# A graph network kernel on one core: counted chunks multiplied in twenty even portions, first gathered rows used later, six-node degree windows

## The chip, the cores and the metric

The kernel runs on one core of one Trainium2 chip. Its engines are TensorE (PE for matrix multiplies, PEld for its weight loads), VectorE (DVE), ScalarE (ACT), GpSimd (POOL) and SyncE (SP), which here only starts DMAs. The metric is device microseconds (us) of one execution; lower is better.

## What is computed

6,250 nodes carry 128 features, 206,250 edges are sorted by their destination. A graph convolution comes first: layer norm, linear layer, batch norm, then a sum over edges weighted by degrees. Then a perceptron takes the node, the sum of the edge features of its edges, and one global vector.

```python
h = jnp.maximum(_layernorm(x, axis=-1), 0.0)
H = h @ W.T + b;  H = (H - mu) * rsqrt(var + EPS) * gamma + beta      # batch norm over the nodes
deg_hat = 1.0 + segment_sum(ones, dst);  dinv = rsqrt(deg_hat)
out = segment_sum(H[src] * (dinv[src] * dinv[dst])[:, None], dst) + H * (dinv * dinv)[:, None]
x = x + relu(out)
h = jnp.maximum(_layernorm(x, axis=-1), 0.0)
agg = segment_sum(edge_attr_128, dst)
m = relu(concat([h, agg, u[0]]) @ W1 + b1);  m = relu(m @ W2 + b2);  x = x + m @ W3 + b3
```

## The kernel before

The edges are cut into 3 blocks of 27 chunks (S = 27, CC = 81). A chunk is 4 groups of 5 tiles of 128 edges, so 20 tiles (CT). The kernel runs in stages, each an `nc.Block` whose end all engines await.

**Preparation** (lines 244 to 574). SP loads `dst`, `x`, `src` and the weights (`raw_d`, `xs`, `raw_s`, `w_raw`, `cols`). VectorE finds the smallest and largest destination of each tile and group (`tile_min`, `lim`), makes offsets inside a tile (`drow`) and inside a group (`grow`), and TensorE turns those rows into columns through the two banks `turn` (`turn_rows`). VectorE saves five such turns (`rel`, `drel`), ScalarE three (`lo_int`, `index`). TensorE then works out the node number of each slot into `ps_slot` (lines 498 to 509). VectorE takes `bn_stats` of 49 blocks of `x`, and with the ScalarE root of the variance these give the layer norm. After that a pipeline of 13 pieces of four blocks runs: ScalarE normalises (`h_ring`), TensorE transposes (`turn_h`), ScalarE copies (`ht_ring`), TensorE multiplies (`apply_linear`), ScalarE saves into `acc` (line 456). Beside it degrees are counted: `make_hot` compares `rel` with 32 node offsets for 9 chunks at once (9 batches), `count` sums it with 45 one-column matmuls a batch. `make_low` and `make_blocks` then make one-hot numbers of the nodes, and `place_degrees` multiplies them. VectorE at last splits `src` into a low and a high part (lines 417 to 420).

**Rows** (lines 579 to 665). Each of 13 pieces is scaled (ACT, `scaled`), transposed (PE, `ps_rows`), multiplied by the root degree (DVE, `row_ring`), stored by DMA to `scaled_h_table` and kept as a high and low part in `table_sb` (ACT line 619, DVE line 637). The rings have two buffers. A small block follows (lines 723 to 734) in which POOL makes the constants `iota_lo` and `iota_key` and half of `acc` is cleared by POOL, half by DVE.

**Main loop** (lines 781 to 1063): 27 steps, in each two counted chunks of the first and last block and one gathered chunk of the middle one. A counted chunk `d` is treated without gathers: VectorE makes one-hot `lo_hot` and `key_hot` for four tiles at once (a quad, two buffers), TensorE multiplies them tile by tile into `ps_counts` (`build`; a pair of tiles has one of two banks), ScalarE copies each pair into `counts_sb`, and TensorE multiplies the finished chunk with 49 blocks of `table_sb` (`multiply`). The 49 multiplies of chunk `d-1` lie between the builds of chunk `d`, beginning at its fifth tile. For the gathered chunk, POOL issues 20 indirect DMAs a step (540 in all, 128 rows each), four to a buffer, four buffers: group n waits for `rows_used` of group n-4. TensorE sums gathered rows (`sum_rows`) and the edge features (`sum_attr`) by one-hot matrices; where in the 20 pairs of a step they stand is written in `SUMS`. `place_sums` and `place_product` turn a result into its window, VectorE adds it to `acc` (`add`, line 931).

**Perceptron** (lines 1066 to 1323): again in 13 pieces, over all engines.

## Time and profile before

| | us |
|---|---|
| runs of before: median (lowest to highest of 3) | 1000.69 (999.41 to 1001.79) |
| the profiled execution: its time | 999.84 |
| its span, first to last instruction | 998.1 |
| preparation, to VectorE's last instruction | 0 to 119.6 |
| rows, then constants and cleared sums | 121.2 to 147.4, 148.5 to 156.0 |
| main loop, first gather to last placed product | 163.5 to 909.9 |
| perceptron | 910.9 to the end |

PE is busy for 82% of the span, POOL for 63%, DVE for 59%, ACT for 53%. The part of the profile by slices of the span shows the stages: PE is at 8 or 9 tenths in the main loop alone. POOL's busy time leaves out what its instructions take to be issued, so a POOL that never rests shows less than full. An idle time in a row stands in brackets with what ended it; "issue" is a time in which nothing that the profile shows was awaited.

### The profile page before, as it was taken

What the parts mean: (1) busy time and instruction counts of PE and PEld (TensorE: products, weight loads), DVE (VectorE), ACT (ScalarE), POOL (GpSimd) and SP (SyncE); (2) the same over time, 40 slices, a digit from 0 to 9 for tenths busy, and PEclk for the clock granted to TensorE, in tenths of its full rate; (3) what the DMA queues carried; (4) which work ended last, traced back from release to release, by engine and by line L of the source; (5) the groups of instructions that cost most, each with busy time, mean ns of one, the idle gap of its engine ahead of it and who ended that gap; (6) DMA issues with size and microseconds to landing.
All of it is one profiled execution on the core that took longest, in us unless ns stands there. A gap on an engine that the chain in (4) does not pass through costs nothing. (4 is left out here: it accounts for less than half of the span.)

```text
span 998.1 us, 23249 instructions
## 1 busy us (share of the span) xinstructions
PE 821.4 (82%) x9338; PEld 666.1 (67%) x9338; DVE 587.2 (59%) x1266; ACT 529.6 (53%) x949; POOL 624.0 (63%) x592
## 2 busy tenths in 40 slices
PE   0795152799899899989989989998999899997487
PEld 0663131588687788868878868887888788885245
DVE  5985865365566465546646655555555456552944
ACT  0383061355556456546646655554556455553685
POOL 2000116777777777777777777777777777772514
PEclk9987555799999899999999999999999899998989
DMA  7000044466666566646646665666666566644003
GB/s 186 12 2 1 2 129 140 144 203 207 206 200 196 174 209 207 209 154 210 207 157 207 207 206 165 202 206 197 198 197 198 167 196 200 206 152 123 23 22 108
DMA packets 83735, 158.04 MB, mean 158 GB/s; under 512 B 11558, under 2 KB 31332, under 8 KB 83628
## 3 DMA queue, kind: packets, MB, share of 16 engines
q1 hardware_dynamic: 66348, 121.11, 36.6%
q0 software_dynamic: 17280, 35.42, 12.6%
q8 instruction: 77, 1.26, 0.5%
q14 instruction: 30, 0.25, 0.1%
HBM read 150.08 MB, written 6.41 MB: 157 GB/s over the span
## 5 line engine op out<-in xcount | busy, mean ns | idle before, releaser
L811 POOL DMA_INDIRECT gathered<-scaled_h_table,index x540 | 568.0, 1052 | 171.7 <-issue 162.1
L823 ACT CAST counts_sb<-ps_counts 128x588 fp32r<-128x588 f32 x540 | 393.0, 730 | 337.8 <-PE ps_counts L982 330.3
L997 PE MATMUL ps_product<-table_sb,counts_sb 128*120 128x256 f32 x2646 | 480.4, 318 | 0.0
L997 PEld LDWEIGHTS ps_product<-table_sb,counts_sb 128*120 128x120 f32 x2646 | 395.1, 190 | 0.4 <-ACT counts_sb L823 0.3
L982 PE MATMUL ps_counts<-key_hot,lo_hot 128*128 128x294 bf16 x1080 | 305.5, 309 | 49.7 <-ACT counts_sb L823 30.5
L881 DVE TENSOR_TENSOR key_hot<-key,iota_key 128x1176 bf16<-128x1176 f16 x270 | 206.6, 765 | 0.0
L876 DVE TENSOR_TENSOR lo_hot<-src_lo,iota_lo 128x512 bf16<-128x512 f16 x270 | 115.0, 426 | 142.8 <-PE ps_counts L982 142.8
L982 PEld LDWEIGHTS ps_counts<-key_hot,lo_hot 128*128 128x128 bf16 x1080 | 105.9, 103 | 135.1 <-ACT counts_sb L823 58.7
L931 DVE TENSOR_TENSOR acc<-acc,ps_product 128x96 f32 (+1 forms) x135 | 36.5, 270 | 135.6 <-PE ps_product L1045 134.1
L1015 PE MATMUL ps_sums<-attr,attr_hot 128*32 128x128 f32 x2160 | 71.7, 279 | 2.2 <-DMA attr<-in_edge_attr_dram 2.2
L1029 PE MATMUL ps_sums<-gathered,rows_hot 128*32 128x128 f32 x1080 | 49.1, 285 | 27.3 <-DMA gathered<-scaled_h_table,index 27.3
L1015 PEld LDWEIGHTS ps_sums<-attr,attr_hot 128*32 128x32 f32 x2160 | 57.0, 111 | 10.6 <-issue 3.2
L589 POOL MEMSET acc<- 128x6346 f32 x1 | 5.4, 5387 | 88.2 <-issue 88.2
L1029 PEld LDWEIGHTS ps_sums<-gathered,rows_hot 128*32 128x32 f32 x1080 | 24.2, 109 | 41.2 <-DMA gathered<-scaled_h_table,index 29.4
L915 DVE TENSOR_TENSOR product<-ps_product,product_low 120x128 f32<-120x128 f32 x54 | 15.5, 288 | 53.5 <-ACT product_low L832 53.5
L890 DVE TENSOR_TENSOR attr_hot<-rel,iota_w 128x640 f32<-128x640 int16 x54 | 44.2, 819 | 0.9 <-PEq L756 0.9
L1165 POOL TENSOR_TENSOR x_ring<-xs,b_rows 128x512 f32<-128x512 f32 (+1 forms) x13 | 15.7, 1211 | 38.5 <-DVE y_ring L1221 33.7
L1045 PE MATMUL ps_product<-place_hot,sums_sb 128*128 128x96 f32 x216 | 36.6, 273 | 0.0
L1015 PE MATMUL ps_sums<-attr,rows_hot 128*32 128x128 f32 x1080 | 35.1, 275 | 0.0
L1045 PEld LDWEIGHTS ps_product<-place_hot,sums_sb 128*128 128x128 f32 x216 | 32.6, 200 | 0.1
L1015 PEld LDWEIGHTS ps_sums<-attr,rows_hot 128*32 128x32 f32 x1080 | 27.8, 110 | 3.9
L149 DVE TENSOR_TENSOR deg_hot<-rel,iota_deg 128x5760 bf16<-128x5760 int16 x9 | 28.2, 3147 | 2.5 <-PE ps_low L181 2.5
(194 smaller groups left out, 700.7 us busy)
## 6 DMA issues: line engine op xcount, KB each, us to landing
attr<-in_edge_attr_dram SPq DMA_DIRECT2D x80, 1280.0 KB
gathered<-scaled_h_table,index POOLq DMA_INDIRECT x540
scaled_h_table<-row_ring SPq DMA_DIRECT2D x12, 256.0 KB, 2.3
xs<-in_x_dram SPq DMA_DIRECT2D x12, 256.0 KB, 5.3
out_dram<-y_ring SPq DMA_DIRECT2D x12, 256.0 KB, 2.3
attr<-in_edge_attr_dram SPq DMA_DIRECT2D x1, 640.0 KB
attr<-in_edge_attr_dram SPq DMA_DIRECT2D x2, 320.0 KB
raw_d<-in_dst_dram SPq DMA_DIRECT2D x1, 540.0 KB
```

The source lines that it names most:

```text
L149: v.tensor_tensor(hot[b % 2][:], offsets.unsqueeze(2).to_broadcast(whole), iota_deg[:].unsqueeze(1).to_broadcast(whole), ALU.is_equal).the ...
L811: pool.indirect_dma_start(gathered[:, n % GATHERS, g, :], None, table, bass.IndirectOffsetOnAxis(ap=index[:, s * CG + g, t:t + 1], axis=0) ...
L823: act.copy(counts_sb[d % 2][:, :, 2 * k * WT:(2 * k + 2) * WT] .rearrange("p h (t n) -> p t h n", n=WT), ps_counts[n % 2][:, :, 0:KEYS].re ...
L876: v.tensor_tensor(lo_hot[:, n % 2], src_lo[:, tiles].rearrange("p (b c) -> p b c", c=2).unsqueeze(2) .to_broadcast(whole), iota_lo[:].unsq ...
L881: v.tensor_tensor(key_hot[:, n % 2], key[:, tiles].rearrange("p (b c) -> p b c", c=2).unsqueeze(2) .to_broadcast(whole), iota_key[:].unsqu ...
L890: return v.tensor_tensor(target[:], offsets.unsqueeze(2).to_broadcast(whole), iota_w[:].unsqueeze(1).to_broadcast(whole), ALU.is_equal)
L931: v.tensor_tensor(win, win, new, ALU.add).then_inc(added, 1)
L982: pe.matmul(ps_counts[n // 2 % 2][:, c, 0:KEYS], lo_hot[:, b, half, :, c], key_hot[:, b, half, :, c], start=True, stop=True).then_inc(buil ...
L997: ins = pe.matmul(ps_product[d % 2][0:CP, 0:2 * P], counts_sb[d % 2][:, h, :], table_sb[:, h, :, :].rearrange("p a f -> p (a f)"), start=( ...
L1015: ins = pe.matmul(ps_sums[g * W:(g + 1) * W, 1, 0:P], hot[:, g * GT + t, :], attr[:, (a * CG + g) % ATTRS, t * P:(t + 1) * P], start=(t == ...
L1029: ins = pe.matmul(ps_sums[g * W:(g + 1) * W, 0, 0:P], rows_hot[:, g * GT + t, :], gathered[:, n % GATHERS, g, :], start=(t == 0), stop=(t ...
L1045: ins = pe.matmul(ps_product[place_bank(n)][:, first:first + WC], sums_sb[:, k, :], place_hot[:, n % 2, :], start=True, stop=True)
```

## The change

Main loop: the 49 multiplies of a counted chunk are cut into 20 portions instead of 16, and they begin at the third tile of the next chunk (LAG = 2) and end at the second tile of the one after it. The places of sums and joins move by a pair or so. In the first step the gathered rows are used later (`FIRST_SUMS`). Preparation: degrees are counted over windows of six nodes per tile (`drel`, WT) instead of 32 per group, with one matmul a chunk instead of five; one-hot arrays have chunks as their innermost index; ScalarE saves all turns, eleven instead of eight; `src` is split before the turn, by VectorE on rows and POOL's casts; POOL makes `by_slot`, `by_count` and `by_dense`; `x` comes in four parts; the chunk limits (`chunk_row`, `chunks_ok`) are computed after the layer norm statistics; most batch norm statistics come after the degrees. Rows: three buffers for two, and POOL clears `acc` there. The block of constants between rows and main loop is gone; the constants are made in the preparation. Core of the diff:

```diff
         def make_hot(v, b):
-            whole = [P, DB, W, CT]
-            offsets = flat(rel)[:, b * DB * CT:(b + 1) * DB * CT].rearrange("p (c k) -> p c k", k=CT)
+            whole = [P, DB, WT, CT]
+            first = b * DB if b * DB < DN else b * DB - DN
+            offsets = (flat(drel, 2) if b * DB < DN else flat(drel_last, 1))[:, first * CT:(first + DB) * CT]\
+                .rearrange("p (c k) -> p c k", k=CT)
...
         def make_low(v, r):
-            whole = [P, S, P]
-            v.tensor_tensor(low_hot[:, r], node_low[:, r * S:(r + 1) * S].unsqueeze(2).to_broadcast(whole),
-                            iota_lo_deg[:].unsqueeze(1).to_broadcast(whole), ALU.is_equal)
+            if r >= 2:
+                v.wait_ge(placed_deg, r - 1)
+            whole = [CP, P, S]
+            return v.tensor_tensor(low_hot[r % 2][:], node_low[:, r * S:(r + 1) * S].unsqueeze(1).to_broadcast(whole),
+                                   iota_node[:], ALU.is_equal)
...
+        def finish_degrees(v, link, ps_tally):
+            make_low(v, 0)
+            make_low(v, 1)
+            make_blocks(v, 0)
+            make_blocks(v, 1)
+            link(make_blocks(v, 2))
             v.wait_ge(counted, BATCHES)
+            link(v.tensor_copy(tally[:], ps_tally[0:CP, 0:CC]))
+            weigh_blocks(v, 0)
+            weigh_blocks(v, 1)
+            link(make_low(v, 2))
+            weigh_blocks(v, 2)
...
-                for t in range(GT):
-                    ins = pe.matmul(ps_tally[:, k:k + 1], by_tile[:, t, :], ones_col[:], start=(t == 0),
-                                    stop=(t == GT - 1))
+                ins = pe.matmul(ps_tally[0:CP, k:k + 1], hot[b % 2][:, c].rearrange("p n t -> p (n t)"), ones_col[:],
+                                start=True, stop=True)
...
+                            (dense_row, [[0, CT], [1, WT]], 0), (iota_node, [[1, P], [0, S]], 0),
+                            (iota_lo, [[1, P], [0, 2]], 0), (iota_key, [[1, KEYS], [0, 2]], 1)):
...
                     pool.wait_ge(src_in, 16 * ROW_LOADS)
-                    pool.tensor_copy(src_f[:], raw_s[:]).then_inc(src_cast, 1)
+                    pool.tensor_copy(raw_s[:, 1, :].bitcast(F32), raw_s[:, 1, :]).then_inc(lows_ok, 1)
+                    pool.wait_ge(split, 1)
+                    pool.tensor_copy(lo_row[:], lo_row[:].bitcast(I32)).then_inc(lows_ok, 1)
+                    pool.tensor_scalar(hi_row[:], hi_row[:].bitcast(I32), float(WT), 1.0, ALU.mult, ALU.add)\
+                        .then_inc(lows_ok, 1)
...
+                    for k in range(X_PARTS):
+                        v.wait_ge(x_in[k], 16)
+                        for b in range(k * XB, (k + 1) * XB):
+                            v.bn_stats(stats[:, b, :], xs[:, b, :])
+                        if k == X_PARTS - 2:
+                            v.wait_ge(src_in, 16 * ROW_LOADS)
...
+                            ins.then_inc(split, 1)
...
+                    layer_norm_stats(v, link, stats, mean, var, rstd, shift, var_ok, root_ok, norm_ok)
                     v.wait_ge(rows_t, 1)
                     v.tensor_reduce(chunk_row[:, 0, :], ps_low[0:1, 0:R * GB].rearrange("a (c g) -> a c g", g=CG),
...
-                    for k in range(SRC_TURNS):
-                        save_src(k)
+                    for k in range(TURNS):
+                        save_turn(k)
...
-                    pe.wait_ge(lims, 2)
+                    pe.wait_ge(by_ok, 1)
                     pe.wait_ge(chunks_ok, 1)
...
+                    for b in range(2, BATCHES):
                         make_hot(v, b)
+                        if b >= 5:
+                            bn_part(b - 5)
+                    finish_degrees(v, link, ps_low)
+                    for c in range(BATCHES - 5, CHUNKS):
                         ins = bn_part(c)
...
+        ROWS = 3
...
                     pool.memset(acc[:, 1, :], 0.0)
+                    pool.memset(acc[:, 0, NB * P:], 0.0)
+                    for c in range(CHUNKS):
+                        pool.wait_ge(scaled_ok, c + 1)
+                        pool.memset(h_t[:, c * NC:c * NC + width(c) * P], 0.0)
...
-            with nc.Block() as block:
-                @block.gpsimd
-                def _(pool):
-                    pool.iota(iota_lo[:], [[1, P], [0, 2]], base=0, channel_multiplier=0,
-                              allow_small_or_imprecise_dtypes=True)
...
-        FIRST_PART = 4
-        PART = {q: range(NB * (q - FIRST_PART) // (CT - FIRST_PART), NB * (q + 1 - FIRST_PART) // (CT - FIRST_PART))
-                for q in range(FIRST_PART, CT)}
+        LAG = 2
+        PART = [range(NB * j // CT, NB * (j + 1) // CT) for j in range(CT)]
...
+        FIRST_SUMS = {2: SUMS[2], 9: SUMS[9], 14: [(3, 0), (3, 1)], 16: SUMS[16], 17: [(3, 2)], 19: [(3, 3), (3, 4)]}
...
                                         build(d, q)
-                                        if d >= 1 and q in PART:
-                                            multiply(d - 1, PART[q])
-                                    for what, t in SUMS.get(p, ()):
+                                        k = d - 1 if q >= LAG else d - 2
+                                        if k >= 0:
+                                            multiply(k, PART[(q - LAG) % CT])
+                                    for what, t in (SUMS if s else FIRST_SUMS).get(p, ()):
...
+                            for q in range(LAG):
+                                multiply(DN - 2, PART[CT - LAG + q])
                             multiply(DN - 1, range(NB))
```

## Rows read from the trace of the kernel before

**Rows 1.** Page, costliest groups: operation, count, busy us, mean ns, idle before and its releaser

```profile
L811 POOL DMA_INDIRECT gathered<-scaled_h_table,index x540 | 568.0, 1052 | 171.7 <-issue 162.1
L881 DVE TENSOR_TENSOR key_hot<-key,iota_key 128x1176 bf16<-128x1176 f16 x270 | 206.6, 765 | 0.0
L149 DVE TENSOR_TENSOR deg_hot<-rel,iota_deg 128x5760 bf16<-128x5760 int16 x9 | 28.2, 3147 | 2.5 <-PE ps_low L181 2.5
```

**Rows 2.** Timeline of POOL in the main loop: start us, duration us, instruction

```profile
163.46 1.12 POOL L811 DMA_INDIRECT gathered<-scaled_h_table,index  x1 [7.48 <-POOLq L756]
...
504.07 1.61 POOL L811 DMA_INDIRECT gathered<-scaled_h_table,index  x1 [0.30 <-issue]
...
510.15 0.94 POOL L811 DMA_INDIRECT gathered<-scaled_h_table,index  x1 [0.30 <-issue]
...
894.76 0.95 POOL L811 DMA_INDIRECT gathered<-scaled_h_table,index  x1 [0.30 <-issue]
```

**Rows 3.** Timeline of TensorE and VectorE in the main loop

```profile
483.87 0.71 PE L982 MATMUL ps_counts<-key_hot,lo_hot 128*128 128x294 bf16 x4
485.13 0.30 PE L982 MATMUL ps_counts<-key_hot,lo_hot 128*128 128x294 bf16 x1 [0.55 <-ACT counts_sb L823]
...
504.10 0.76 DVE L881 TENSOR_TENSOR key_hot<-key,iota_key 128x1176 bf16<-128x1176 f16 x1
...
509.52 0.71 PE L982 MATMUL ps_counts<-key_hot,lo_hot 128*128 128x294 bf16 x4
...
516.31 0.43 PE L1029 MATMUL ps_sums<-gathered,rows_hot 128*32 128x128 f32 x8 [2.99 <-DMA gathered<-scaled_h_table,index]
...
901.09 6.01 PE L997 MATMUL ps_product<-table_sb,counts_sb 128*120 128x256 f32 x49
```

**Rows 4.** Timeline of the preparation up to the first transposed piece

```profile
12.44 0.83 DVE L310 CAST edge_f<-raw_d 108x1280 f32<-108x1280 int32 x1 [11.19 <-DMA raw_d<-in_dst_dram]
...
31.27 1.78 POOL L297 CAST src_f<-raw_s 108x1920 f32<-108x1920 int32 x1 [23.86 <-DMA raw_s<-in_src_dram]
...
33.93 9.52 DVE L377 BATCH_NORM_STATS2 stats<-acc 128x6 f32<-128x128 f32 x49
...
35.44 1.16 ACT L429 CAST index<-turn 128x540 int32<-128x540 f32 x1
...
36.46 0.50 PE L498 MATMUL ps_slot<-of_chunk,by_slot 108*128 108x27 f32 x2
...
45.12 0.60 PE L509 MATMUL ps_slot<-ones_row,dense_row 1*120 1x27 f32 x2
...
47.57 1.08 PE L520 MATMUL turn<-ident,h_ring 128*128 128x128 f32 x4 [1.85 <-ACT h_ring L444]
```

**Rows 5.** Timeline of the rest of the preparation

```profile
54.47 0.69 ACT L456 ACTIVATE acc<-turn,cols 128x512 f32<-128x512 f32 x1
...
57.06 0.69 ACT L456 ACTIVATE acc<-turn,cols 128x512 f32<-128x512 f32 x1
...
94.30 0.93 ACT L456 ACTIVATE acc<-turn,cols 128x512 f32<-128x512 f32 x2 [0.48 <-PE turn L528]
...
95.63 11.08 DVE L161 TENSOR_TENSOR low_hot<-node_low,iota_lo_deg 128x3456 f16<-128x3456 f16 x3
...
110.73 1.31 PE L189 MATMUL ps_high<-block_hot,low_hot 128*128 128x49 f16 x27 [16.25 <-DVE block_hot L172]
...
119.41 0.20 DVE L422 TENSOR_TENSOR dinv<-dinv,ps_high 128x49 f32<-128x49 f32 x1
```

**Rows 6.** Stretches: from:to, length, busy by engine, granted TensorE clock, DMA share, GB/s

```profile
60.00:70.00 10.00, 9.20 (x147) 7.13 (x145) 10.00 (x7) 8.26 (x18) 0.00 (x0) 0.98 0.02 4
70.00:80.00 10.00, 8.25 (x103) 5.66 (x102) 9.42 (x7) 6.78 (x15) 0.00 (x0) 0.68 0.00 0
```

**Rows 7.** Timeline of the block between rows and main loop, and of what follows it

```profile
148.48 1.54 POOL L726 IOTA iota_lo<- 128x256 f16 x1 [21.85 <-ACTq L723]
...
156.49 0.18 DVE L743 TENSOR_SCALAR iota_w<-iota_w 128x32 f32<-128x32 f32 x1 [4.58 <-PEq L723]
```

More of the change, by code:

```diff
@@ L270, in _ @@
                     sp.wait_ge(src_in, 16 * ROW_LOADS)
-                    sp.wait_ge(x_in, 32)
+                    for k in range(X_PARTS + 1):
+                        sp.wait_ge(x_in[k], 16)
                     sp.wait_ge(w_in, 16 * W_LOADS)
@@ L370, in _ @@
                     v.tensor_copy(span_int[:], span_row[:, 0:2])
-                    for k in range(DST_TURNS):
-                        save_dst(k)
-                    v.wait_ge(x_in, 32)
-                    for b in range(NB):
-                        ins = v.bn_stats(stats[:, b, :], xs[:, b, :])
-                    link(ins)
-                    layer_norm_stats(v, link, stats, mean, var, rstd, shift, var_ok, root_ok, norm_ok)
                     v.wait_ge(w_turned, 1)
```

350 lines of the change are left out of this document (176 added, 174 removed).

## The prediction

> **What bounds the kernel now.** I read the page's groups first, then the timeline of the main loop engine by engine, then the timeline of the preparation. The main loop holds three quarters of the span, and TensorE is its busiest engine, which invites the reading that TensorE bounds it. POOL's own timeline says otherwise. The first gather starts at 163.46 and the last of 540 at 894.76 [rows 2], so one comes every 731.3 / 539 = 1.357 us. Its rows are 1.05 us of work and 0.30 us of "issue" before the next [rows 1, 2]: POOL never rests and waits for nobody. Twenty gathers are a step, 27.1 us. TensorE does a step in 509.52 - 483.87 = 25.65 us where no gather holds it up [rows 3]. It overtakes POOL by 1.5 us a step and gives that back in stalls of some 3 us, as at 516.31, where it waits 2.99 us for gathered rows [rows 3]. So the reader is to see two engines of nearly the same pace, and the slower one is POOL.
>
> The preparation is a chain through VectorE. Its last instruction is at 119.41 [rows 5], and gathers start 44 us behind it, after rows, constants and the pass block.
>
> **The main loop, part by part.** Even portions remove a stall. Before, the first four builds of a chunk have no multiplies between them, and the fifth waits for ScalarE to empty a bank: four builds and a wait of 0.55 us take 485.13 - 483.87 = 1.26 us [rows 3]. There are two such places a step, so TensorE's own step falls by 1.1 to 1.5 us, from 25.65 to some 24.3 us. With 49 multiplies over 20 tiles a pair of tiles takes about 0.9 us (a multiply is 6.01 / 49 = 0.123 us [rows 3]), still above the 0.73 us that ScalarE needs for a pair, so no new wait follows there. This gain is taken at nothing: what is late next is the gather, as it already was. TensorE waits 2.8 us a step instead of 1.5.
>
> POOL's pace is the term that decides. A gather is 0.94 us when undisturbed, as at 510.15, and 1.61 us at worst, as at 504.07 [rows 2], where VectorE began a `key_hot` at 504.10 and ended it 0.76 us later [rows 3]. The mean is 1.052 [rows 1], so 540 x 0.11 = 60 us are lengthening; there are 270 `key_hot` [rows 1], and it comes to 0.22 us for each. The change makes as many of them, of the same size. If gathers and `key_hot` meet by chance, one of 0.765 us costs its square over two and over the distance of gathers, 0.765 x 0.765 / 2 / 1.357 = 0.216 us, which is what is seen. So I take the pace as unchanged. Bounds: single steps of 20 gathers lie between 25.6 and 27.6 us on this timeline; all steps at the low end of a full one (26.3) would give -20 us, all at the high end +14 us.
>
> Here the Trainium skill speaks against my reading of one culprit. GPSIMD Engine Reference, section Key points, says that POOL shares SBUF interfaces with VectorE and meets contention from VectorE instructions with two SBUF inputs. All one-hot comparisons have two such inputs, `lo_hot` and `attr_hot` too; by that rule more than `key_hot` would lengthen gathers and more than 60 us would be lost by chance. The row has 60, and the measurement decides; by either count the change adds no such instruction to a step.
>
> First step: rows are used at pair 14, not pair 6. Gather 17 needs the first of the four buffers free, 16 x 1.357 = 22 us after the first gather. TensorE reaches pair 14 after two loads of edge features and nine builds at some 0.8 us, at 19 to 22 us. I take 0, bound +3.
>
> End: the last gather ends at 895.71. The group that ends with the gather of 510.15 (done 511.09) is awaited until 516.31, so landing takes 5.2 us [rows 2, 3]; the last lands near 900.9, and the last chunk's products begin at 901.09 [rows 3]. There is no slack to win. The change leaves five more products behind it, 5 x 0.123 = 0.6 us, and TensorE arrives there from a wait, perhaps at the lower clock: +1.5 us in all, bounds 0 to +3.
>
> **The preparation.** Three things go from VectorE's path. The hot arrays shrink from 5760 to 1080 columns: 3.15 us [rows 1] at that row's rate become about 0.7 us, nine times. `low_hot` costs 11.08 / 3 = 3.7 us each [rows 5], 1.07 ns an element; now the innermost index is packed in both inputs, as in `key_hot` (0.765 us for 1176 elements, 0.65 ns with its fixed part [rows 1]). I take 2.0 us, bounds 1.9 and 3.7. The Trainium skill (VectorE: DVE Perf Modes, section What auto-detection actually checks) gives the faster mode to 16-bit tensors with step one; by it I am at the low end, without it the sum would be 2.5 us worse. The split of `src` leaves the end.
>
> But new waits come in, and I follow them in time.
> - `dst` still lands at 12.44 and `src` at 31.27 [rows 4]. VectorE has its limits, rows and 36 of the 49 `bn_stats` (9.52 / 49 = 0.19 each [rows 4]) done near 30, splits `src` to 33.1 (four operations on 640 columns, about 0.45 us each at the rate of `key_hot`), and POOL's two casts (1280 of the 1920 columns of 1.78 us each [rows 4]) end near 35.5.
> - Four more turns follow, one every 1.2 us by ScalarE's 1.16 [rows 4], to 41.5, and only then ScalarE's table load and root: normalising starts near 43.9 (45.8 before).
> - `chunk_row` now stands behind the layer norm on VectorE, and TensorE's slot matmuls wait for it. They go from 36.46 to 45.72 before, 9.3 us [rows 4], hidden under statistics. Now they run from about 45.1 to 54.4 with ScalarE's pipeline behind them: the first transposes start at 54.4 where they started at 47.57 [rows 4]. That cover is lost, 7 us.
> - Then ScalarE paces the 13 pieces, 57.06 - 54.47 = 2.59 us each [rows 5]. Before, the pieces waited for counts that waited for hot arrays, and the last ended at 95.2 [rows 5]. Now the first save is near 57.9 and the last near 85.2.
> - TensorE is busy some 2.1 of each 2.59 us. Where it was busy 9.20 of 10 us the granted clock was 0.98, and at 8.25 of 10 it was 0.68, a mix of the two levels 2.4 and 1.2 GHz [rows 6]. At the lower level a piece takes TensorE some 3.5 us, 0.9 more than ScalarE. I take a third of the pieces, +4 us; bounds 0 and +11.
> - Behind the last piece: 27 placing matmuls (1.31 us [rows 5]), which free a buffer, `make_low(2)` 2.0, weighing 0.8, nine batch norm statistics at 0.6, the aggregate and the last addition: 9.6 us.
>
> The end is 85.2 + 4 + 9.6 = 98.8 instead of 119.6: -20.8 us. Bounds: -27 (clock held, slot matmuls at the higher clock) and -11 (low clock throughout, slow compares, or POOL's new iota and casts late).
>
> **Rows and constants.** A third buffer does not help a chain in which ScalarE copies what VectorE has just made: I take -0.3 us for the end, bounds -2 and +2 (POOL now clears memory beside VectorE). The block of constants goes from 148.48 to 156.49 [rows 7], 8.0 us; an entry of the next block remains, some 0.8 us: -7.2, bounds -6.5 and -8. Its two iotas and the large new one lie early on POOL, which had been idle until 31.27 [rows 4].
>
> **Sum.** -20.8 - 7.2 - 0.3 + 1.5 = -26.8 us, against the profiled execution's 999.84 (span 998.1 and 1.7 around it), so 973.0; against the median of 1000.69, which lies 0.85 above it, 973.9. The forecast is 973.9.
>
> **Rivals.**
> - *The loop does get faster.* Speaks for it: TensorE is the busiest engine. Against: POOL's unbroken row of gathers. If the new rhythm kept `key_hot` off the starts of gathers, a step would be 25.0 us (20 x 1.25): 60 us less, 914. Half of that gives 944. Chance 7%.
> - *Slower, by rhythm.* TensorE now waits at gathers several times a step, VectorE follows TensorE, and so `key_hot` starts hang on POOL's own beat. If each met a gather at its worst point, 0.67 us for 0.22, it would be 270 x 0.45 = +121 us, 1095. It decides from 0.32 us a piece, where it eats the 27 us gained. Against: the mean is that of chance, and stalls fell at several places. Chance 5%.
> - *The preparation keeps its length.* The late `chunks_ok` and the lower clock take the gain: with -8 of its 21 us the result is 987. It would show in TensorE's slot matmuls and in the saves of `acc`. Chance 10%.
> - *The rows of the first step come too late*: POOL stalls by the 3 us bounded above, 977; this lies inside the forecast.
>
> **How the numbers follow.** Forecast 78%, with its own range 960 to 987 from the bounds above. The range given is 956 to 989. A measurement of this kernel can tell about 0.2%, 2 us. Faster by more 0.92, within it 0.02, slower 0.06 (the rhythm, and a rest).
>
> **What would show it.** Right: gathers start near 135, still one every 1.36 us with 0.30 us of issue between; TensorE's wait on gathered rows grows to over 60 us in all; ScalarE's wait of 0.55 us in the builds is gone; slot matmuls stand near 45 to 54; VectorE's last preparation instruction near 99; main loop length unchanged at about 747 us. Wrong: POOL waiting for `ps_sums`, a mean gather away from 1.05 us, or a preparation that ends after 108.

## The result, and the profile after

The changed kernel takes 994.74 us (median of 26 runs, 987.11 to 1001.53) against 1000.67 us (26 runs, 998.03 to 1003.93) for the kernel before: a ratio of 0.9933, 95% interval 0.9913 to 0.9954. It is 6 us faster where 27 were forecast, and its time lies above the range. The profiled execution took 987.26 us, at the low end of its own runs; its span is 985.5 us, 12.6 less than before.

Groups of the page after, columns as in [rows 1]:

```profile
L836 POOL DMA_INDIRECT gathered<-scaled_h_table,index x540 | 581.5, 1077 | 173.9 <-issue 163.1
L906 DVE TENSOR_TENSOR key_hot<-key,iota_key 128x1176 bf16<-128x1176 f16 x270 | 206.3, 764 | 0.0
L1055 PE MATMUL ps_sums<-gathered,rows_hot 128*32 128x128 f32 x1080 | 51.0, 284 | 45.7 <-DMA gathered<-scaled_h_table,index 45.7
```

Timeline of POOL after, the first and the last gather, as [rows 2]:

```profile
136.33 1.17 POOL L836 DMA_INDIRECT gathered<-scaled_h_table,index  x1 [9.64 <-POOLq L781]
...
881.17 0.94 POOL L836 DMA_INDIRECT gathered<-scaled_h_table,index  x1 [0.30 <-issue]
```

The reader is to see two things in these two rows. Gathers start at 136.33 instead of 163.46: the 27.1 us of preparation and constants are there. But 539 intervals now take 744.8 us, 1.382 each, where they took 731.3, 1.357 each. The loop gives 13.5 us back, and what is left at the last gather (894.76 - 881.17) is 13.6. Behind it 14.5 us pass to the last placed product (14.7 before), and the perceptron takes 1.3 us more than before: together the 12.6 us of the span. `key_hot` is as long as before (764 and 765 ns) and there are as many; the mean gather grew from 1052 to 1077 ns. POOL still never rests, and TensorE's waits on gathered rows grew from 27.3 to 45.7 us. The step of TensorE without such a wait fell from 25.65 to 25.07 us, and the wait of 0.55 us in the builds is gone. That brought nothing, since POOL sets the pace.

Timelines after: VectorE, POOL, TensorE and ScalarE in the preparation, as [rows 4, 5]:

```profile
11.21 6.21 DVE L362 CAST edge_f<-raw_d 108x1280 f32<-108x1280 int32 x1 [5.68 <-DMA raw_d<-in_dst_dram]
...
6.32 5.67 POOL L315 IOTA iota_node<- 120x3456 f16 x1
11.95 1.52 POOL L315 IOTA iota_lo<- 128x256 f16 x1
13.44 3.29 POOL L315 IOTA iota_key<- 128x588 f16 x1
...
50.18 0.60 PE L535 MATMUL ps_slot<-of_chunk,by_slot 108*128 108x27 f32 x2 [5.30 <-issue]
...
59.30 1.12 PE L557 MATMUL turn<-ident,h_ring 128*128 128x128 f32 x4
...
90.00 0.93 ACT L486 ACTIVATE acc<-turn,cols 128x512 f32<-128x512 f32 x2 [0.48 <-PE turn L565]
...
92.69 2.03 DVE L170 TENSOR_TENSOR low_hot<-node_low,iota_node 120x3456 f16<-120x3456 f16 x1 [7.16 <-PE ps_high L208]
...
101.01 0.15 DVE L445 TENSOR_TENSOR dinv<-dinv,ps_high 128x49 f32<-128x49 f32 x1
```

A cast that took 0.83 us [rows 4] takes 6.21 here. It ends at 17.42, just after POOL's row of new iotas (16.73). All behind it on VectorE is some 5 us late, and so are the slot matmuls (50.2 to 59.3 where 45.1 to 54.4 was forecast).

### The profile page after: what moved, and what is told of

It reads as the page before. It is cut to its first block and busy times, and to the rows that moved or that the text cites. A ratio compares the mean times of both kernels' runs of the same rounds, so it can differ in the third digit from the quotient of the medians.

```text
span 985.5 us, 22647 instructions
## 1 busy us (share of the span) xinstructions
PE 833.4 (85%) x9029; PEld 672.3 (68%) x9029; DVE 554.5 (56%) x1253; ACT 536.5 (54%) x957; POOL 653.3 (66%) x615
## 5 line engine op out<-in xcount | busy, mean ns | idle before, releaser
L836 POOL DMA_INDIRECT gathered<-scaled_h_table,index x540 | 581.5, 1077 | 173.9 <-issue 163.1
L1023 PE MATMUL ps_product<-table_sb,counts_sb 128*120 128x256 f32 x2646 | 523.5, 330 | 0.0
L1023 PEld LDWEIGHTS ps_product<-table_sb,counts_sb 128*120 128x120 f32 x2646 | 422.6, 194 | 0.4 <-issue 0.2
L1008 PE MATMUL ps_counts<-key_hot,lo_hot 128*128 128x294 bf16 x1080 | 336.3, 314 | 17.5 <-DVE key_hot L906 10.6
L1008 PEld LDWEIGHTS ps_counts<-key_hot,lo_hot 128*128 128x128 bf16 x1080 | 111.2, 104 | 96.4 <-issue 22.1
L1055 PE MATMUL ps_sums<-gathered,rows_hot 128*32 128x128 f32 x1080 | 51.0, 284 | 45.7 <-DMA gathered<-scaled_h_table,index 45.7
L1080 PE MATMUL ps_product<-place_hot,product 120*128 120x96 f32 x108 | 25.4, 317 | 1.5 <-DVE place_hot L933 0.9
L638 PE MATMUL ps_rows<-ident,scaled 128*128 128x128 f32 x49 | 13.6, 435 | 15.0 <-ACT scaled L650 14.9
```

The lines of the kernel that those rows point to most:

```text
L836: pool.indirect_dma_start(gathered[:, n % GATHERS, g, :], None, table, bass.IndirectOffsetOnAxis(ap=index[:, s * CG + g, t:t + 1], axis=0) ...
L1008: pe.matmul(ps_counts[n // 2 % 2][:, c, 0:KEYS], lo_hot[:, b, half, :, c], key_hot[:, b, half, :, c], start=True, stop=True).then_inc(buil ...
L1023: ins = pe.matmul(ps_product[d % 2][0:CP, 0:2 * P], counts_sb[d % 2][:, h, :], table_sb[:, h, :, :].rearrange("p a f -> p (a f)"), start=( ...
L1055: ins = pe.matmul(ps_sums[g * W:(g + 1) * W, 0, 0:P], rows_hot[:, g * GT + t, :], gathered[:, n % GATHERS, g, :], start=(t == 0), stop=(t ...
L1080: pe.matmul(ps_product[place_bank(n)][:, 2 * P:2 * P + WC], product[:, d % 2, :], place_hot[0:CP, n % 2, :], start=True, stop=True).then_i ...
```

## Experiments

All ratios are to the kernel before, with 95% intervals. "Pace" is the time from the first to the last gather over 539, from POOL's timeline.

**The changed kernel again.** No edit.

> The changed kernel itself, for a second profile on another chip. Theory A (rhythm): gathers are lengthened where a key_hot starts just ahead of them, how often depends on the run, and so the stretch from first to last gather is 745 us or more (a pace of 1.38 us or more, mean gather 1.077 us or more) while the first gather stays at 136 us within 1 us. Theory B (the variation lies ahead of the loop or behind it): the first gather or the tail moves by several us and the pace stays at 1.382 us. Time 987 to 1001 us.

995.15 us, ratio 0.9922 (0.9889 to 0.9955). The variation lies ahead of the loop, as the second theory has it. This profiled execution had a span of 993.1 us. The loop is the same (1.382 us a gather), but the first gather is at 143.56 instead of 136.33. The two part inside the pipeline of pieces. TensorE's timeline in the first execution, then in this one:

```profile
64.52 0.63 PE L557 MATMUL turn<-ident,h_ring 128*128 128x128 f32 x4
```

```profile
64.55 1.09 PE L557 MATMUL turn<-ident,h_ring 128*128 128x128 f32 x4
```

Stretches of the first execution and of this one, columns as in [rows 6]:

```profile
60.00:90.00 30.00, 24.57 (x154) 15.78 (x154) 16.56 (x27) 28.19 (x66) 0.00 (x0) 0.93 0.00 1
```

```profile
60.00:90.00 30.00, 30.00 (x136) 20.83 (x136) 15.02 (x26) 23.23 (x53) 0.00 (x0) 1.00 0.00 1
```

Four transposes begin at the same moment and take 0.63 or 1.09 us. In the one case ScalarE paces the pieces (28.19 of 30 us) and a piece takes 2.58 us; in the other TensorE does (30.00 of 30) and eight pieces in a row take 3.47 us, 8 x 0.89 = 7.1 us in all. This is the rival of the prediction in which TensorE stays at the lower clock, with 3.5 us a piece. The clock in the second row, 1.00, seems to deny it. An earlier stretch of the two executions, in which TensorE has the same work and needs the same time, shows that it cannot be taken as it stands:

```profile
55.00:60.00 5.00, 5.00 (x20) 4.49 (x21) 0.55 (x4) 0.00 (x0) 0.00 (x0) 0.50 0.00 0
```

```profile
55.00:60.00 5.00, 5.00 (x21) 4.49 (x22) 0.56 (x4) 0.00 (x0) 0.00 (x0) 1.00 0.00 0
```

The trace of the second execution holds no entry of the clock ahead of 94.1 us, and a time without an entry is printed as 1.00. Its first entry is the full clock from 94.1 on, and the first four transposes that are short again (0.66 us) start at 93.97. In the first execution the entries go from 0.50 to 1.00 at 64.5, and the short transposes begin at 64.52. So the long transposes are those at 1.2 GHz and the short ones those at 2.4, up to 64 us in one execution and up to 94 us in the other; why the clock rises at these times is left open, as TensorE does the same work up to 64 us in both. Fourteen profiled executions share this preparation, and in each the short transposes begin within 1 us of an entry of the full clock: five have it near 64 us and their first gather at 136.1 to 136.4, two at 78.5 and 85.4 us with the gather at 139.8 and 141.8, seven at 93 to 94 us with the gather at 143.2 to 143.7. The median of 994.7 is close to this run, with the late clock; the profiled 987.3 has the early one.

**The two halves of the change.** One kernel keeps the new preparation and has the loop's order of before, the other the reverse.

```diff
-        LAG = 2
-        PART = [range(NB * j // CT, NB * (j + 1) // CT) for j in range(CT)]
+        FIRST_PART = 4
+        PART = {q: range(NB * (q - FIRST_PART) // (CT - FIRST_PART), NB * (q + 1 - FIRST_PART) // (CT - FIRST_PART))
+                for q in range(FIRST_PART, CT)}
...
-                                    if p == 5 and s >= 1:
+                                    if p == 3 and s >= 1:
                                         place_sums(3 * s - 1)
```

> The changed kernel with the main loop's schedule of before (16 portions from the fifth tile, old places, rows of the first step early); preparation, three row buffers and moved constants stay. Theory A (the new schedule makes the rhythm bad): the pace falls back to 1.357 us, mean gather 1.05 us, first gather at 136 us, time 972 to 976 us. Theory C (gathers are longer because of something outside the schedule, such as the moved constants or the start in the loop): pace stays at 1.38 us or more, time 988 to 995 us.

> The kernel before with the changed main loop schedule alone. Theory A: first gather at 163.5 us, pace 1.38 to 1.40 us, time 1012 to 1025 us. Theory C: pace 1.357 us, time 1000 to 1002 us (the tail grows by about 1 us).

The old loop behind the new preparation: 977.58 us, ratio 0.9794 (0.9761 to 0.9826). The new loop behind the old preparation: 1016.82 us, ratio 1.0181 (1.0156 to 1.0205). First and last gather, POOL's timelines of the one and of the other:

```profile
136.39 1.16 POOL L836 DMA_INDIRECT gathered<-scaled_h_table,index  x1 [9.64 <-POOLq L781]
...
864.65 0.94 POOL L836 DMA_INDIRECT gathered<-scaled_h_table,index  x1 [0.30 <-issue]
```

```profile
163.29 1.12 POOL L811 DMA_INDIRECT gathered<-scaled_h_table,index  x1 [7.49 <-POOLq L756]
...
911.73 0.94 POOL L811 DMA_INDIRECT gathered<-scaled_h_table,index  x1 [0.30 <-issue]
```

The pace is 1.351 and 1.389 us. So the two halves are separate and add up: the preparation alone brings 1000.7 - 977.6 = 23 us, the new loop costs 16 to 17 us in either company (1016.8 - 1000.7, 994.7 - 977.6).

**Who lengthens the gathers.** Three edits of the changed kernel: `key_hot` made for the first two quads alone, `lo_hot` made for the first two quads alone, and `key_hot` made ahead of `lo_hot` in each quad.

```diff
-                                v.tensor_tensor(lo_hot[:, n % 2],
+                                ins = v.tensor_tensor(lo_hot[:, n % 2],
...
                                 whole = [P, 2, KEYS, 2]
+                                if n >= 2:
+                                    ins.then_inc(hots, 1)
+                                    return
                                 v.tensor_tensor(key_hot[:, n % 2],
```

> The changed kernel, in which key_hot is made for the first two quads only and read again for all others; its counts are therefore left wrong, no other work is left out. Theory A (key_hot lengthens gathers): mean gather falls to 0.94 to 0.96 us, pace 1.25 to 1.26 us, first to last gather 675 us, time about 915 to 920 us. Theory D (gathers are lengthened by VectorE instructions of any kind or by DMA load): mean gather stays above 1.02 us, time above 955 us.

```diff
-                                v.tensor_tensor(lo_hot[:, n % 2],
+                                if n < 2:
+                                    v.tensor_tensor(lo_hot[:, n % 2],
```

> The changed kernel, in which lo_hot is made for the first two quads only; its counts are left wrong, no other work is left out. Without key_hot 28 us of 72 us lengthening were left. Theory E (each one-hot comparison with two inputs in SBUF lengthens gathers in proportion to its time): here 35 to 50 us stay, mean gather 1.01 to 1.04 us, pace 1.31 to 1.34 us. If key_hot alone did it: 60 us or more stay, pace 1.36 us or more.

```diff
-                                v.tensor_tensor(lo_hot[:, n % 2],
...
                                                 iota_key[:].unsqueeze(1).to_broadcast(whole), ALU.is_equal)
+                                whole = [P, 2, P, 2]
+                                v.tensor_tensor(lo_hot[:, n % 2],
```

> The changed kernel with key_hot made ahead of lo_hot in each quad. If long waits come from chance meetings alone (rival), the pace is that of chance, 1.35 to 1.36 us. If the events are locked (theory A), the number of gathers that start within 0.25 us behind a key_hot start moves away from 90 in either way, and the pace with it, between 1.33 and 1.42 us; time 960 to 1015 us.

The gathers' group of each page, in this order:

```profile
L836 POOL DMA_INDIRECT gathered<-scaled_h_table,index x540 | 538.5, 997 | 173.9 <-issue 161.8
```

```profile
L836 POOL DMA_INDIRECT gathered<-scaled_h_table,index x540 | 571.8, 1059 | 173.9 <-issue 160.9
```

```profile
L836 POOL DMA_INDIRECT gathered<-scaled_h_table,index x540 | 579.8, 1074 | 173.9 <-issue 161.5
```

An undisturbed gather is 0.943 us, 509 for 540, so the lengthening is 72 us in the changed kernel, 29 without `key_hot`, 62 to 63 without `lo_hot`, 70 to 71 with their order reversed. The times are 952.85 and 977.26 (one execution each) and 990.69, ratio 0.9894 (0.9847 to 0.9941). Without `key_hot` neither theory is met (a mean gather of 0.94 to 0.96 us, or above 1.02): it is 0.997. Without `lo_hot` more is left than the 35 to 50 us of its theory. With the order reversed the pace (1.379) hardly moves.

Each removal also shifts the order of all that is left, so the three numbers don't add up to shares. The trace gives them directly, if each gather is put down to the VectorE instruction that was under way when it started (number of gathers, their lengthening in us):

| | `key_hot` | `lo_hot` | `attr_hot`, `rows_hot` | any other, or none |
|---|---|---|---|---|
| kernel before | 103, 27.7 | 136, 25.4 | 29, 5.2 | 272, 0.4 |
| changed kernel | 165, 55.4 | 71, 13.0 | 30, 3.6 | 274, 0.3 |
| without `key_hot` | 1, 0.6 | 70, 6.8 | 50, 21.5 | 419, 0.4 |
| without `lo_hot` | 148, 53.4 | none | 27, 8.9 | 365, 0.3 |

Two engines' timelines of the kernel before show one of the 136:

```profile
511.29 0.42 DVE L876 TENSOR_TENSOR lo_hot<-src_lo,iota_lo 128x512 bf16<-128x512 f16 x1
511.40 1.13 POOL L811 DMA_INDIRECT gathered<-scaled_h_table,index  x1 [0.30 <-issue]
511.62 0.76 DVE L881 TENSOR_TENSOR key_hot<-key,iota_key 128x1176 bf16<-128x1176 f16 x1
```

All four one-hot comparisons lengthen gathers, and no other instruction of the loop does: outside them no gather of the kernels before and after is longer than 0.943 us by more than 0.011. (Most of the 136 and of the 71 have a `key_hot` right behind the `lo_hot`, so part of these two numbers can be its doing.) In the kernel before, `key_hot` had less than half of it, in the changed one it has three quarters.

Sorting the gathers by the time since a `key_hot` started gives the shape of the disturbance, in the changed kernel: starting 0 to 0.2 us behind it 0.50 us longer (89 gathers), 0.2 to 0.4 us behind 0.31 (19), 0.4 to 0.6 us behind 0.14 (32), later nothing. A gather that starts beside the comparison loses what is left of it, less some 0.15 us; one that has been under way for 0.4 to 1.0 us when `key_hot` starts is 0.01 to 0.05 us longer in the mean. The kernel before has 27 gathers in the first of these classes, the changed one 89, the new loop with the old preparation 93, the old loop with the new preparation 44. The Trainium skill (GPSIMD Engine Reference, Key points) ties such contention to VectorE instructions with two SBUF inputs, or in a mode that uses two ports. All four comparisons read two SBUF tensors, and `acc`, `product` and `place_hot`, which read one (`place_hot` beside a number per partition), cost nothing in the table: the trace agrees.

**Old portions at the changed places.** The changed kernel with the sixteen portions of before and nothing else undone.

```diff
-                                        k = d - 1 if q >= LAG else d - 2
-                                        if k >= 0:
-                                            multiply(k, PART[(q - LAG) % CT])
+                                        if d >= 1 and q in PART:
+                                            multiply(d - 1, PART[q])
```

> The changed kernel with the 16 portions of before (from the fifth tile) and the changed places of sums and joins. Theory A1 (the even portions make the rhythm: a pair of tiles falls from 1.0 to 0.9 us): the pace returns to 1.35 to 1.36 us and the time to 972 to 980 us. Theory A2 (the places make it): pace stays at 1.38 us, time 987 to 1001 us.

947.03 us, ratio 0.9459 (0.9438 to 0.9480), far below both theories (972 to 980 us, or 987 to 1001). Its group of gathers, and two neighbouring steps on TensorE's timeline:

```profile
L837 POOL DMA_INDIRECT gathered<-scaled_h_table,index x540 | 537.5, 995 | 173.9 <-issue 164.2
```

```profile
531.90 1.30 PE L1042 MATMUL ps_sums<-attr,rows_hot 128*32 128x128 f32 x40
557.78 1.30 PE L1042 MATMUL ps_sums<-attr,rows_hot 128*32 128x128 f32 x40
```

TensorE's step is 25.88 us, and from the fourth step on POOL's twenty gathers take 25.9 too, step after step, with neither waiting for the other: POOL's idle stays at 0.30 us of issue, TensorE waits 7.1 us for rows in all, and that in the first steps. Only 10 gathers start within 0.2 us behind a `key_hot`. The order of work in the step, not its amount, is worth 47 us against the changed loop, and 30 against that of before behind the same preparation (977.58).

**Is it the length of the step?** One theory was that POOL's pace falls into step with TensorE's wherever TensorE's step is long enough. Repeated build matmuls (the same result written twice) lengthen the step: seven in the changed kernel, two with the old loop, seven with the old portions at the changed places.

```diff
+        PAD = {14: 3, 34: 4}
...
+                                for _ in range(PAD.get(n % (2 * CT), 0)):
+                                    pe.matmul(ps_counts[n // 2 % 2][:, c, 0:KEYS], lo_hot[:, b, half, :, c],
+                                              key_hot[:, b, half, :, c], start=True, stop=True)
```

> The changed kernel with seven needless repeats of a build matmul a step (three before tile 14, four before tile 34), 0.12 us each. TensorE's step without gather waits is 25.07 us now, 25.65 us before, 25.88 us with the 16 portions and new places (947 us), where all 27 steps but the first were alike and POOL's step was 25.9 us. Theory G (the length of TensorE's step decides: close above 20 gathers with few meetings, it never waits for a gather and the two stay in a good phase): TensorE's step becomes about 25.9 us, gather waits nearly vanish, pace 1.30 to 1.31 us, time 947 to 960 us: slower TensorE, faster kernel. Rival (only the order of work in a step decides): pace stays at 1.37 to 1.39 us, time 987 to 1001 us.

```diff
+        PAD = {14: 1, 34: 1}
```

> The kernel old_loop (changed preparation, loop schedule of before, 977 us) with two needless repeats a step. Theory G: TensorE's step goes from 25.65 to 25.9 us and pace from 1.351 to 1.30 us, time near 947 us. Rival (the order of work decides): pace stays near 1.35 us, time near 977 us.

> The kernel old_parts (947 us) with the seven repeats. Theory G: TensorE's step becomes 26.7 us and it bounds the loop, 27 x 0.85 = 23 us more: 967 to 973 us; gathers wait for ps_sums at times. A rival by which repeats help by themselves: 947 us or less.

988.24 us (0.9866, 0.9830 to 0.9902), 985.50 us (0.9835, 0.9798 to 0.9872) and 979.09 us (one execution). TensorE's free step is 26.0, 25.93 and 26.81 us. POOL's steps are 26.6 to 29.3 us in the first (pace 1.387), 27.3 in the mean in the second (1.367), and in the third they lock again, at 26.8 us in nearly every step. The length alone does not decide: at 25.9 to 26.0 us one order locks and two do not. The theory fell. In the two kernels that do not lock TensorE still stalls for rows. What holds is narrower: where the order lets POOL get down to TensorE's step, POOL stays there, at 25.9 and at 26.8 us.

**Which part of the order?** Even portions with the multiplies begun at the fifth tile (`LAG = 4`); the locked loop with the rows of the first step used early; and the old loop with either TensorE's placing products or ScalarE's and VectorE's part of the changed places.

```diff
-        LAG = 2
+        LAG = 4
...
+                                    if p == 2 and s >= 1:
                                         save_low(2 * s - 2)
```

> The changed kernel with twenty even portions, but begun at the fifth tile of the next chunk and ended at the fourth of the one after it, instead of the third and second (two of ScalarE's saves follow later). If the even spread is what costs, because no tile is left without multiplies: as the changed kernel, 987 to 998 us, pace 1.38 us. If the lag of two tiles is what costs: a step near 25.9 us, 945 to 965 us.

```diff
-                                    for what, t in (SUMS if s else FIRST_SUMS).get(p, ()):
+                                    for what, t in SUMS.get(p, ()):
```

> Sixteen portions and the changed places as in the run of 947 us, but the rows of the first step used where they were before. Theory 1: every later step settles by itself at the step of TensorE (POOL's 20 gathers took 25.9 us in each, TensorE's step 25.88), whatever the start: 944 to 950 us, first one or two steps apart. Theory 2: the late rows of the first step set the one phase in which gathers miss key_hot; without them it is the loop of 1.351 us a gather again: 974 to 980 us.

```diff
-                                    if p == 3 and s >= 1:
+                                    if p == 5 and s >= 1:
                                         place_sums(3 * s - 1)
-                                    if p == 4 and s >= 1:
+                                    if p == 6 and s >= 1:
                                         place_product(2 * s - 2)
```

> Old portions, old places on ScalarE and VectorE, but TensorE's placing products moved later by a pair or two as in the change. Theory 1: what TensorE's own order does decides, since VectorE's key_hot follows TensorE's builds: POOL's steps 25.9 us, 944 to 955 us. Theory 2: the order on VectorE (join, adds, attr_hot between the quads) decides: no change from the run with all old places, 974 to 980 us.

```diff
-                                    if p == 3:
+                                    if p == 6:
                                         save_sums(3 * s)
...
-                                    if b == 6 and s >= 1:
-                                        join(2 * s - 1)
-                                    if b == 7 and s < S - 1:
-                                        make_attr_hot(3 * s + 3)
+                                    if b == 7:
+                                        if s >= 1:
+                                            join(2 * s - 1)
+                                        if s < S - 1:
+                                            make_attr_hot(3 * s + 3)
```

> Old portions, TensorE's placing products where they were before, but ScalarE's saves and VectorE's joins, adds and attr_hot moved as in the change. Theory 1 (TensorE's order decides): 974 to 985 us, with some waits of TensorE for products that VectorE now joins later. Theory 2 (VectorE's order decides): POOL's steps 25.9 us, 944 to 955 us.

- `LAG = 4`: 995.35 us, 0.9923 (0.9894 to 0.9952), pace 1.381. The even spread has the bad meetings at either lag (93 in the first class). But two of ScalarE's saves moved with this edit and brought waits of 1.75 us a step, so its step is 26.57 us; that the lag of two tiles plays no part is likely from this run, not shown.
- Rows early in the first step: 951.75 us, 0.9507 (0.9475 to 0.9538). The first gather is at 139.8, and all steps from the fourth are 25.9 us. The start does not matter here, the steps settle by themselves.
- TensorE's places alone: 1056.15 us, 1.0531 (1.0484 to 1.0578). Both theories missed. VectorE's and TensorE's timelines, then POOL's, around one such place:

```profile
515.18 0.36 DVE L957 TENSOR_TENSOR acc<-acc,ps_product 128x192 f32 x1 [4.83 <-PE ps_product L1071]
...
516.88 0.36 PE L1008 MATMUL ps_counts<-key_hot,lo_hot 128*128 128x294 bf16 x1 [1.85 <-DVE key_hot L907]
...
519.68 0.95 POOL L837 DMA_INDIRECT gathered<-scaled_h_table,index  x1 [3.50 <-PE ps_sums L1055]
```

  VectorE's add waits 4.83 us for a placed product, the next `key_hot` is queued behind it, TensorE's build waits for that, and POOL at last for a buffer. The places of the three engines belong together.
- ScalarE's and VectorE's places alone: 1001.86 us, 0.9996 (0.9970 to 1.0022), pace 1.400, 100 gathers in the first class, slower than both theories (974 to 985 us, or 944 to 955). So neither half of the places locks; only all of them with the old portions do. Why that order does was not found.

**The preparation.** A kernel with POOL's three large iotas behind its casts; the same with `chunk_row` ahead of the statistics and the old loop; this preparation with the locked loop; and a last one with `iota_lo` and `iota_key` at the start and `iota_node` behind `by_count`.

```diff
-                            (dense_row, [[0, CT], [1, WT]], 0), (iota_node, [[1, P], [0, S]], 0),
-                            (iota_lo, [[1, P], [0, 2]], 0), (iota_key, [[1, KEYS], [0, 2]], 1)):
+                            (dense_row, [[0, CT], [1, WT]], 0)):
...
                         .then_inc(lows_ok, 1)
+                    for target, pattern, base in (
+                            (iota_node, [[1, P], [0, S]], 0), (iota_lo, [[1, P], [0, 2]], 0),
+                            (iota_key, [[1, KEYS], [0, 2]], 1)):
+                        pool.iota(target[:], pattern, base=base, channel_multiplier=0,
+                                  allow_small_or_imprecise_dtypes=True).then_inc(late, 1)
```

> The old loop with the changed preparation, and in it only POOL's three iotas put behind its casts; chunk_row stays behind the layer norm. If the cast of 6.21 us (0.83 before) is what made VectorE 5.4 us late and all of it is on the path: 972 us, first gather near 131, cast 0.8 us again. If the layer norm waits elsewhere anyway: 977 us, as the old loop with the preparation as changed.

```diff
+                    v.wait_ge(rows_t, 1)
+                    v.tensor_reduce(chunk_row[:, 0, :], ps_low[0:1, 0:R * GB].rearrange("a (c g) -> a c g", g=CG),
+                                    AX.X, ALU.min)
...
                     for k in range(X_PARTS):
```

> The old main loop schedule, the changed preparation, and in it two moves: POOL makes iota_node, iota_lo and iota_key behind its casts, and VectorE computes chunk_row ahead of the layer norm statistics. Theory F (POOL's iota stretched VectorE's first cast from 0.83 to 6.2 us, and the slot matmuls stood on the path): the cast takes 0.8 us again, slot matmuls start near 40.5 us, the first transposes near 50 us instead of 59.3, gathers at about 127 us (134 where TensorE's clock is low), time 963 to 972 us. Rival (both lie beside other work): gathers at 136 us as before, time 977 us.

> The preparation of best (iotas behind the casts, chunk_row early) with the loop of old_parts (16 portions, changed places). If the good phase is reached from any start: first gather at 127 us, 27 steps of 25.9 us, 937 to 940 us. If the phase depends on the moment the loop starts: pace above 1.33 us and 950 us or more.

```diff
+                            (iota_lo, [[1, P], [0, 2]], 0), (iota_key, [[1, KEYS], [0, 2]], 1)):
...
                     ins.then_inc(by_ok, 1)
+                    pool.iota(iota_node[:], [[1, P], [0, S]], base=0, channel_multiplier=0,
+                              allow_small_or_imprecise_dtypes=True).then_inc(consts, 1)
```

> The version of 944.8 us, with POOL's three large iotas where VectorE does no operation with one float32 source: iota_lo and iota_key ahead of the landing of dst, iota_node behind by_slot and by_count, beside the layer norm statistics. Theory 1: an operation of VectorE with one 32-bit source that meets a POOL iota waits for its end (the cast took 6.21 us beside them at the start, a 49-column TENSOR_SCALAR took 5.32 us for 0.19 beside iota_node at 36), and the statistics do not: cast 0.8 us, statistics 0.19 each, the TENSOR_SCALAR 0.2 us, root 5 us earlier. Theory 2: all of VectorE slows beside an iota: the 36 statistics take over 9 us for 7.05. On the time: TensorE is at its slot matmuls until 50.6 either way and transposes only then, so at most 1 or 2 of the 5 us reach the end: 941 to 945 us; were the statistics stretched: 947 or more.

The expectation of the first speaks of the old loop, but the kernel run has the changed loop, so it is to be held against the changed kernel and its own timeline: 989.45 us, 0.9878 (0.9846 to 0.9910), first gather 139.9. The cast is 0.83 us again and the slot matmuls start at 46.5 instead of 50.2. This execution has the late clock (the full clock from 89.6 us on), so its first gather is to be held against 143.6: 3.7 us of the 5.4 are won. The rest of the wait has moved. VectorE, then POOL:

```profile
36.05 5.32 DVE L111 TENSOR_SCALAR mean<-mean 128x49 f32<-128x49 f32 x1
...
35.63 5.70 POOL L349 IOTA iota_node<- 120x3456 f16 x1
```

An operation on 49 columns takes 5.32 us (0.19 in the changed kernel) and ends with the iota. With the limits computed early the slot matmuls no longer stand behind the layer norm on VectorE: they start at 41.5, and the stretched operation lies beside them. That is 964.98 us with the old loop, 0.9658 (0.9632 to 0.9683), first gather at 127.33 (with the early clock). With the locked loop it is the best version, 944.81 us, 0.9440 (0.9412 to 0.9469); its profiled execution has the late clock again, first gather at 134.79.

The last kernel missed (941 to 945 us were expected): 953.45 us, 0.9534 (0.9518 to 0.9550), first gather 145.29, the loop locked as before. VectorE, then POOL:

```profile
11.51 0.83 DVE L364 CAST edge_f<-raw_d 108x1280 f32<-108x1280 int32 x1 [5.97 <-DMA raw_d<-in_dst_dram]
...
21.06 7.13 DVE L385 TENSOR_SCALAR grow<-edge_f,lim 108x640 f32<-108x640 f32 x3
...
29.02 5.79 DVE L393 COPY chunk_start<-chunk_row 1x81 f32<-1x81 f32 x1
...
22.54 5.89 POOL L326 TENSOR_TENSOR by_count<-in_chunk,tile_min 108x120 f32<-108x120 f32 x1
...
29.08 5.68 POOL L338 IOTA iota_node<- 120x3456 f16 x1
```

The first two iotas end ahead of the cast, which is short. But `grow` (1.87 us in the version of 944.8 us) and a `by_count` of POOL (0.63 there) take 5.3 us more each, side by side with no iota; and a copy of 81 numbers ends with `iota_node`. Together these put the slot matmuls at 52.5 instead of 41.7, and the first gather at 145.29 instead of 134.79. The statistics never ran beside the iota, so whether they would be stretched stays open, and so does the pair at 22.5.

## Why the prediction missed

- **What bounds the loop**: right. POOL never rests in either kernel, TensorE's step shrank by 0.6 us (1.1 to 1.5 were forecast: both waits of 0.55 us went, but half of that came back elsewhere in the step) and the end did not move with it. Its waits on rows grew to 45.7 us, not to over 60 as forecast; its step shrank less and POOL's grew.
- **The pace "taken as unchanged"**: this is the step that failed. It was argued that 60 us of lengthening are what chance gives for 270 `key_hot`, 0.216 us each, so any order would give it. Two things in it are wrong. The agreement was luck: in the kernel before only 27.7 of the 58.8 us fall on gathers that started beside a `key_hot`, 0.10 us each, and the rest on those beside the other comparisons, which the prediction knew as a possibility and set aside. And the order was not one of chance. By chance 270 x 0.2 / 1.357 = 40 gathers would start in each 0.2 us behind a `key_hot`, which at the measured 0.50, 0.31 and 0.14 makes 38 us (an estimate from these rows): the kernel before lay below it with 27.7, the changed one lies above it with 55.4. Over the complete kernels the lengthening goes from 27 to 82 us with the same comparisons; it hangs on the order of work. The term was 0 and measured +13.5 us against before, +17 against the old loop behind the same preparation. The rhythm rival named the mechanism and put its own threshold at 0.32 us a `key_hot`; all lengthening over 270 came to 72 / 270 = 0.27, 0.22 before, so it took half of the gain and did not turn the sign. The bound of +14 held; the value taken within the bounds did not.
- **The preparation's -20.8**: the sum came out (101.01 for 98.8, first gather 136.3 for about 135), and that is luck: two terms in it cancel. The last save of `acc` was at 90.9, not 85.2 + 4 = 89.2: the cast beside POOL's iotas cost 5.4 us, which was bounded as "POOL's new iota late" but not priced; the clock's +4 was 0 in that execution, as the full clock came before the pieces were paced. In half of the profiled executions it came only at 93 to 94 us, eight pieces ran at 3.47 us (3.5 was forecast) and the term was +7.2, within its bounds of 0 to +11. The profiled 987.3 and 7.2 make 994.5, close to the median of 994.7. The loop's 13.5 us alone make 973.9 + 13.5 = 987.4, inside the range up to 989: the late clock is the second term that was mis-sized.
- **The places in it**: the slot matmuls stood in the path with 9.1 us as forecast, but at 50.2 to 59.3. `low_hot` fell to 2.0 us as taken. Pieces ran at ScalarE's 2.58 us (63.93 to 66.51 for two saves) where the clock was full.
- **The comparison of `low_hot`**: by the Trainium skill (VectorE: DVE Perf Modes, What auto-detection actually checks) 16-bit operands with step one get the faster mode; 2.01 to 2.03 us for 3456 columns, where 3.7 were needed, agrees.
- **Constants block and rows**: right, POOL's first gather came 35.3 us behind VectorE's last preparation instruction (136.33 - 101.01), 44.05 before: 8.7 us less, forecast 7.5. **The end**: last gather to last placed product is 14.5 us, 14.7 before; +1.5 was forecast.
- **Rows of the first step**: no stall of POOL, as taken.

## What to carry to other kernels

Where one engine issues small operations without a pause and another's operations lengthen those that start beside them, the order of a step is a cost of its own: do not take it as an average over chance, list the starts of both, and try a few orders on the chip once the amount of work is fixed. Here the best order was worth 47 us against the changed one and 30 against that of before, more than the 27 forecast for the whole change. And an idle engine is not free cover: what it is given can hold up the neighbour on whose path it does not stand.

## What the runs showed of the hardware that was not expected

- Three VectorE operations with one 32-bit source that started beside a POOL iota ended with POOL's iotas: 6.21 us for 0.83 (cast), 5.32 for 0.19 (49 columns), 5.79 for 0.20 (a copy of 81 numbers). Not every such operation does: a RECIPROCAL of 49 columns took its usual 0.47 us beside `iota_key` in the kernel with late iotas. The Trainium skill (GPSIMD Engine Reference, Key points) speaks of shared SBUF interfaces; such a wait for the whole of POOL's instruction is what these rows show.
- A gather is lengthened by a comparison of two SBUF tensors under way at its start, 0.50 us in the mean right behind the start of a `key_hot` of 0.764, and hardly by one that starts later.
- Two free-running engines can settle into one step: 25.88 us and 26.81 us, in two versions, with neither waiting for the other (between two steps TensorE waits for ScalarE alone).
- One and the same kernel had its full TensorE clock from 64.5 us on in one execution and from 94.1 us on in another, worth 7.2 us of its time. The printed clock of the second was 1.00 all along, because a stretch without an entry is printed so: the length of the same four transposes, 0.63 or 1.09 us, told which level it was.
